# Forming the state update of a gated delta rule from ScalarE's copies instead of VectorE's masked rows

## The chip, the cores and the metric

The kernel runs on the 8 cores of one Trainium2 chip. Every core runs the same program on its own part of the tokens, and the time is the device time in microseconds of the slowest core. A core has TensorE (matrix products into the accumulator memory PSUM), VectorE, ScalarE, GpSimd (which the profile calls POOL) and SyncE with the DMA queues. Each engine takes its instructions in the order of its own list; they wait for each other through semaphores.

## The reference, cut to what matters

The block is an adaptive layer norm, a recurrent mixer and, behind it, six layers of windowed attention and feed-forward. The change touches the recurrence alone, which in the reference is a scan over 2048 tokens, for 8 heads with keys and values of 64:

```python
def step(carry, ins):
    s, mem = carry
    qt, kt, vt, dt, at, bt = ins
    mem = DECAY * mem + dt
    spike = ...                      # (mem > THR), and mem = mem - spike * THR
    alpha = sigmoid(at + asp * spike)
    beta = sigmoid(bt[..., None] + sum(spike * bsp, -1, keepdims=True))
    ...
    s = s * alpha[..., None]
    pred = einsum('bhk,bhkv->bhv', kt, s)
    s = s + (beta * kt)[..., None] * (vt - pred)[:, :, None, :]
    out = einsum('bhk,bhkv->bhv', qt, s)
```

## The kernel before, in words

The recurrence runs in `recurrence()` (from L389). Its 2048 tokens are cut into 16 groups of 128. The spikes of a group come from a chain on VectorE: 32 pairs of a compare (`compare`, L1447) and a scan (`follow`, L1460), each needing the one before. From spikes, projections and norms the engines make the decayed keys, and from these, with small matrix products of 32 by 32 blocks (`matrices`), the matrices that solve 16 tokens at a time. Then 8 steps (`state(g, u)`, two chunks of 8 tokens each) carry the state of 8 heads through the group.

A step before the change: TensorE computes the rows U of the update in PSUM from the value rows and the state (L768, L780), and in the groups that give output also the queries' read of the state, QS (L774). VectorE multiplies U by a mask of the heads, once for each of the two heads that share a quadrant, into `ux` of 128 by 2 x 64 (`u % 4 == 1`, L1469). TensorE multiplies the decayed key rows `kdx` (32 rows, 64 columns) by `ux` (128 columns) in four calls, one for each quadrant of 32 partitions (L789). VectorE adds the result to the state that GpSimd decayed (L1475). In groups with output ScalarE copies U and QS together into `uq` once the mask has been formed (L1159), for the output product (L1000) and the output's sum (L1573). The semaphores are `u_mm`, `ux_ready`, `ds_mm`, `decayed`, `s_ready` and `uq_in`.

The key rows come to `kdx` from a transpose on TensorE (L736) through four instructions of ScalarE (`by_half`, L1164), which count up `drow_in`. Their bank MAT0 is then used for the output matrix bt (L729, `matrices` 33 and 34) and for W (L887, `matrices` 22 and 23), and W becomes the next steps' weights by head (L1203).

The order of each engine is written out as a list of calls `run(part, p + k, u)` in a loop over periods `p`. A period handles one group of every part, each part at its own lead: the spikes of a group are computed three groups ahead of its steps, its matrices one ahead. The first ten groups only build the state. The last six, `gives(g)`, also give output on this core (`output`, one group behind).

Of the kernel before, what the change touches and what calls it, by code (L numbers as in the profile page):

```python
# [8 lines left out]
ALU = mybir.AluOpType  # L9
ACT = mybir.ActivationFunctionType  # L10
# [4 lines left out]
P = 128  # L15
D = 128
H = 8
DK = 64
# [368 lines left out]
def recurrence(nc, s):  # L387
# [18 lines left out]
    with ExitStack() as c:  # L406
# [3 lines left out]
        def full(name, *more):  # L410
# [39 lines left out]
        vbr, kdx = (sb(n, [P, 2, NP, DK]) for n in "vbr kd_rows".split())  # L450
# [6 lines left out]
        ux = sb("ux", [P, 2, DK])  # L457
# [12 lines left out]
                    "tt_mm tt_in tn_in left_mm left_in corner_mm corner_in bt_mm bt_in w_mm wx_ready qx_ready u_mm ux_ready decayed ds_mm s_ready "  # L470
# [42 lines left out]
        with nc.Block() as block:  # L513
# [26 lines left out]
            def _(pool):  # L540
# [152 lines left out]
                for p in range(FIRST_PERIOD, LAST_PERIOD):  # L693
                    run(elements, p, 23)
                    run(state, p - 2, 24)
                    run(elements, p, 22)
                    run(elements, p, 25)
                    run(elements, p, 24)
                    run(state, p - 2, 28)
                    run(elements, p, 33)  # L700
                    run(elements, p, 26)
                    run(elements, p, 28)
                    run(elements, p, 27)
                    run(state, p - 1, 0)
                    run(matrices, p, 5)
                    run(elements, p + 1, 2)
                    run(elements, p + 1, 3)
                    run(state, p - 1, 4)
                    run(matrices, p, 6)
                    run(matrices, p, 33)  # L710
                    run(elements, p + 1, 9)
                    run(state, p - 1, 8)
                    run(elements, p + 1, 13)
                    run(state, p - 1, 12)
                    run(elements, p + 1, 12)
                    run(elements, p + 1, 16)
                    run(elements, p + 1, 15)
                    run(state, p - 1, 16)
                    run(matrices, p, 7)
                    run(elements, p + 1, 4)  # L720
                    run(state, p - 1, 20)

            @block.tensor
            def _(pe):
# [29 lines left out]
                def state(g, u):  # L754
                    t = u // 4
                    n, par = NP * g + t, g % 2
                    opair = NP * outs(g) + t
                    if u % 4 == 0:
# [25 lines left out]
                    elif u % 4 == 2:  # L784
                        if t == 0:
                            pe.wait_ge(q["drow_in"], 4 * g + 4)
                        pe.wait_ge(q["ux_ready"], n + 1)
                        for k in SPREAD:
                            ins = pe.matmul(ps[HALF[k // 2], DS + k % 2, 0:2 * DK], kdx[QUAD[k], par, t, :],  # L789
                                            ux[QUAD[k]].rearrange("p m v -> p (m v)"), start=True, stop=True,  # L790
                                            tile_position=(32 * k, 64 * (k // 2)))
                        ins.then_inc(q["ds_mm"], 1)

                def matrices(g, u):
# [57 lines left out]
                    elif u in (33, 34) and gives(g):  # L852
                        if u == 33:
                            pe.wait_ge(q["drow_in"], 4 * g + 4)
                            pe.wait_ge(q["qa_ready"], outs(g) + 1)
# [23 lines left out]
                    elif u in (22, 23):  # L879
                        if u == 22:  # L880
                            pe.wait_ge(q["corner_in"], g + 1)
                            pe.wait_ge(q["drow_in"], 4 * g + 4)
# [104 lines left out]
                def output(g, u):  # L987
                    if not gives(g):
                        return
                    if u in (0, 1):  # L990
                        if u == 0:
                            if outs(g):
                                pe.wait_ge(q["y_out"], outs(g))
                            pe.wait_ge(q["uq_in"], NP * outs(g) + NP)
# [3 lines left out]
                        for n in share(u, 0, 2, NP):  # L998
                            for k in SPREAD:
                                ins = pe.matmul(ps[QUAD[k], KB, DK * n:DK * n + DK], bt[QUAD[k], outs(g) % 2, n, :],  # L1000
                                                uq[QUAD[k], outs(g) % 2, n, 0:DK], start=True, stop=True,
# [40 lines left out]
                for p in range(FIRST_PERIOD, LAST_PERIOD):  # L1042
                    run(matrices, p - 1, 23)
                    run(elements, p + 1, 2)
                    run(state, p - 2, 30)
                    run(output, p - 2, 0)
                    run(matrices, p, 0)
                    run(state, p - 1, 0)
                    run(output, p - 2, 1)
                    run(matrices, p, 1)  # L1050
                    run(matrices, p, 2)
                    run(state, p - 1, 2)
                    run(matrices, p, 3)
                    run(elements, p + 1, 4)
                    run(elements, p + 1, 5)
                    run(elements, p + 1, 6)
                    run(elements, p + 1, 7)
                    run(state, p - 1, 4)
                    run(matrices, p, 4)
                    run(elements, p + 1, 8)  # L1060
                    run(elements, p + 1, 9)
                    run(elements, p + 1, 10)
                    run(state, p - 1, 6)
                    run(elements, p + 1, 11)
                    run(matrices, p, 5)
                    run(matrices, p, 6)
                    run(state, p - 1, 8)
                    run(output, p - 2, 12)
                    run(fronts, p + 2, 13)
                    run(output, p - 2, 13)  # L1070
# [1496 lines left out]
```

## Time and profile before

| | |
|---|---|
| median of 3 runs | 1505.33 us (1502.02 to 1506.59) |
| the profiled execution | 1506.13 us |
| its span on the slowest core | 1504.3 us (cores 1492.3 to 1504.3) |
| TensorE busy, matmuls | 1193.0 us, 79% |
| VectorE busy | 1170.8 us, 78% |
| ScalarE busy | 868.2 us, 58% |
| GpSimd busy | 716.9 us, 48% |

The busy shares are means over stages that have different limits. The recurrence takes about half of the span; the chain of waits that the profile follows back from the last instruction lies in the attention layers behind it. So the stage of the change is read from views cut to its own stretch: the busy time of each engine there, the waits there, and the timeline of single instructions.

### The profile page before, as it was taken

The page shows a single profiled execution, that of the slowest core. Times are in us where ns is not written, and L with a number is a line of the kernel's source. Part 1 is how long each engine was busy: PE and PEld are TensorE (multiplying, and loading weights), DVE is VectorE, ACT ScalarE, POOL GpSimd, SP SyncE. Part 2 cuts the span into 40 slices and gives each one's busy share as a digit, 9 for nine tenths or more (in the row PEclk, how much of TensorE's full clock was granted, in tenths as well). Part 3 has the DMA queues.
Part 4 walks back from the last instruction along what each step waited for, and adds up shares of the span by engine and source line. Part 5 has one row for each costly group of instructions (what it writes and reads, how often), then busy time and mean ns, then how long its engine had stood idle before and what let it go on. Part 6 is the DMA issues. An engine that isn't in the chain of part 4 may idle for free. (4 is left out here: it accounts for less than half of the span.)

```text
span 1504.3 us, 54277 instructions; the slowest of 8 cores (1492.3 to 1504.3 us)
## 1 busy us (share of the span) xinstructions
PE 1193.0 (79%) x22822; PEld 880.8 (59%) x22822; DVE 1170.8 (78%) x3011; ACT 868.2 (58%) x1817; POOL 716.9 (48%) x687
## 2 busy tenths in 40 slices
PE   4045788888888898988875788888888888898875
PEld 2024666666666677766642466666566566665663
DVE  4668898999889898874225899998799888898871
ACT  4135665555556566664323467777677666776662
POOL 0225676666667776667212444443443444344420
PEclk9556787887878888988767899999999999999995
DMA  2300000000000000000023011131131131211010
GB/s 55 63 0 2 3 4 4 3 4 3 4 3 4 3 4 4 5 4 4 4 78 104 11 29 30 30 104 29 29 103 30 29 104 29 82 50 29 18 41 8
DMA packets 23364, 43.18 MB, mean 29 GB/s; under 512 B 4849, under 2 KB 15537, under 8 KB 22354
## 3 DMA queue, kind: packets, MB, share of 16 engines
q1 hardware_dynamic: 23122, 39.71, 9.0%
q8 instruction: 181, 2.97, 0.8%
q14 instruction: 61, 0.50, 0.1%
HBM read 22.27 MB, written 0.26 MB: 15 GB/s over the span
## 5 line engine op out<-in xcount | busy, mean ns | idle before, releaser
L2063 PE MATMUL ps<-layer_wqkv,xs 128*128 128x512 f32 x392 | 191.7, 617 | 20.9 <-DVE k_parts L2347 6.7
L1460 DVE TENSOR_TENSOR_SCAN ps<-small_consts,ps 128x64 f32<-128x64 f32 x512 | 149.9, 293 | 22.9 <-DVE rc_resets L1414 0.9
L547 POOL TENSOR_TENSOR rc_state_decayed<-rc_state,rc_p 128x256 f32<-128x256 f32 x128 | 92.5, 723 | 88.8 <-DVE rc_state L1475 87.6
L2047 POOL TENSOR_TENSOR pr<-pr,rs 128x1024 f32<-128x1024 f32 x32 | 60.8, 1902 | 133.8 <-DVE rs L2417 133.8
L2063 PEld LDWEIGHTS ps<-layer_wqkv,xs 128*128 128x128 f32 x392 | 70.5, 196 | 87.9 <-issue 86.5
L1447 DVE TENSOR_TENSOR ps<-rc_thresholds,ps 128x60 f32<-128x60 f32 x512 | 112.8, 220 | 10.5
L2258 ACT ACTIVATE pt<-ps 64x512 f32<-64x512 f32 x128 | 75.5, 590 | 58.0 <-PE ps L2126 55.7
L2037 POOL TENSOR_TENSOR qr<-qr,q_parts 128x1024 f32<-128x1024 f32 x32 | 76.6, 2394 | 52.3 <-DVE q_parts L2347 52.3
L2041 POOL TENSOR_TENSOR kr<-kr,k_parts 128x1024 f32<-128x1024 f32 x33 | 77.7, 2355 | 47.9 <-DVE k_parts L2347 47.4
L2114 PE MATMUL ps<-kt,qt 128*64 128x64 f32 x2048 | 69.7, 228 | 29.4 <-DVE qt L2409 15.1
L2210 ACT ACTIVATE squares<-ps 128x1024 f32<-128x1024 f32 x65 | 66.5, 1023 | 41.5 <-PE ps L2063 40.4
L789 PE MATMUL ps<-rc_ux,rc_kd_rows 32*64 32x128 f32 x1024 | 67.2, 332 | 28.4 <-DVE rc_ux L1469 25.8
L2114 PEld LDWEIGHTS ps<-kt,qt 128*64 128x64 f32 x2048 | 66.1, 143 | 38.2 <-issue 38.2
L2020 POOL COPY xs<-xa 64x160 f32<-64x160 f32 x33 | 18.9, 574 | 137.1 <-PE ps L2063 78.2
L2386 DVE TENSOR_REDUCE rn<-squares 128x16 f32<-128x1024 f32 x65 | 78.6, 1209 | 0.0
L1475 DVE TENSOR_TENSOR rc_state<-rc_state_decayed,ps 128x256 f32<-128x256 f32 x128 | 53.0, 414 | 31.0 <-PE ps L789 28.5
L2149 PE MATMUL ps<-ot,layer_wo_pairs 128*128 128x128 f32 x512 | 66.3, 284 | 12.8 <-ACT ot L2267 12.8
L2139 PEld LDWEIGHTS ps<-pt,vs 128*64 128x64 f32 x2048 | 63.9, 141 | 18.6 <-issue 16.2
L2149 PEld LDWEIGHTS ps<-ot,layer_wo_pairs 128*128 128x128 f32 x512 | 62.0, 196 | 16.1 <-ACT ot L2267 15.2
L2139 PE MATMUL ps<-pt,vs 128*64 128x64 f32 x2048 | 68.3, 226 | 1.7 <-ACT pt L2258 1.7
L746 PE MATMUL ps<-conv_out,rc_w 128*128 128x128 f32 x304 | 56.7, 332 | 13.1 <-ACT rc_k_raw L1225 12.8
L1469 DVE TENSOR_TENSOR rc_ux<-ps,small_consts 128x128 f32<-128x128 f32 x128 | 36.4, 284 | 38.0 <-PE ps L780 37.6
(321 smaller groups left out, 3496.1 us busy)
## 6 DMA issues: line engine op xcount, KB each, us to landing
vs<-vs SPq DMA_DIRECT2D x33, 384.0 KB, 3.5
layer_wqkv<-in_wqkv SPq DMA_DIRECT2D x6, 1536.0 KB, 8.2
vs<-vs SPq DMA_DIRECT2D x32, 128.0 KB, 3.4
layer_wo_pairs<-in_wo SPq DMA_DIRECT2D x6, 512.0 KB, 8.2
layer_w<-in_w SPq DMA_DIRECT2D x6, 341.0 KB, 7.3
layer_w<-in_w SPq DMA_DIRECT2D x6, 192.0 KB, 6.7
x_stream<-in_x SPq DMA_DIRECT2D x4, 256.0 KB, 5.8
gate_wff<-in_L_attn_Wff SPq DMA_DIRECT2D x3, 256.0 KB, 4.5
```

The lines of the kernel that those rows point to most:

```text
L547: return pool.tensor_tensor(out, x, y, ALU.mult)
L789: ins = pe.matmul(ps[HALF[k // 2], DS + k % 2, 0:2 * DK], kdx[QUAD[k], par, t, :], ux[QUAD[k]].rearrange("p m v -> p (m v)"), start=True, ...
L1447: dve.tensor_tensor(at_link(k)[:, :, :, 1:], of_block, at_link(k)[:, :, :, 0:1].broadcast_to([P, 2, 2, NTH]), ALU.is_gt).then_inc(q["above ...
L1460: dve.tensor_tensor_scan(links[:, to:to + SCAN], s.ratios, links[:, link(k):link(k) + SCAN], 0.0, ALU.mult, ALU.add).then_inc(q["resets"], 1)
L2037: pool.tensor_tensor(qr[:], qr[:], t2[:], ALU.add).then_inc(q["q_added"], 1)
L2041: pool.tensor_tensor(kr[:], kr[:], t3[:], ALU.add).then_inc(q["k_added"], 1)
L2063: ins = pe.matmul(ps[:, bank0 + m, :], xs[:, j % 2, HALO:HALO + TILE], wqkv[:, l % 2, col + 512 * m:col + 512 * m + 512], start=True, stop ...
L2114: ins = pe.matmul(ps[HALF[k], S0 + f, 64 * m:64 * m + 64], qt[:, m, n, :], kt[:, m, WIN * n:WIN * n + 2 * WIN], start=True, stop=True)
L2139: ins = pe.matmul(ps[HALF[e], O0 + k, 64 * m:64 * m + 64], vs[:, j % 2, 1 - k, DH * (2 * m + e):DH * (2 * m + e) + DH], pt[:, m, 2 * k + e ...
L2149: ins = pe.matmul(ps[:, O0, 0:TILE], wo[:, PLACE[j][0] % 2, m, :], ot[:, m, :], start=(m == 0), stop=(m == PAIRS - 1))
L2258: act.activation(pt[HALF[f], 4 * h:4 * h + 4, :, f, :].rearrange("p m n i -> p (m n) i"), ps[HALF[f], O0 + h, :].rearrange("p (n i) -> p n ...
L2386: dve.tensor_reduce(dst, heads(sq[:, k, :]), AX_X, ALU.add).then_inc(q["ssq"], 1)
```

## The change

The mask on VectorE goes, with the tile `ux` and its semaphore. ScalarE copies U in every group (64 columns, or 128 with QS where there is output) into `uq`, and TensorE multiplies by that copy. The heads are kept apart by the key rows instead: these are evicted from PSUM twice, each time scaled by the mask of one of the two heads of a quadrant, into `kdx` with one more dimension. The update is then eight calls of 64 columns for four of 128. All readers of `drow_in` wait for eight parts. The buffers of `uq` alternate by group, not by output group. The lists of calls on all four engines are new; they start at another point of the period, hold the same calls otherwise, and differ in order.

```diff
-        vbr, kdx = (sb(n, [P, 2, NP, DK]) for n in "vbr kd_rows".split())
+        vbr = sb("vbr", [P, 2, NP, DK])
+        kdx = sb("kd_rows_by_head", [P, 2, 2, NP, DK])
...
-        ux = sb("ux", [P, 2, DK])
...
@@ TensorE, state
-                        if gives(g):
-                            pe.wait_ge(q["uq_in"], opair)
-                            if t == 0:
-                                pe.wait_ge(q["qx_ready"], 2 * outs(g) + 2)
+                        if n:
+                            pe.wait_ge(q["uq_in"], n)
+                        if gives(g) and t == 0:
+                            pe.wait_ge(q["qx_ready"], 2 * outs(g) + 2)
...
                     elif u % 4 == 2:
                         if t == 0:
-                            pe.wait_ge(q["drow_in"], 4 * g + 4)
-                        pe.wait_ge(q["ux_ready"], n + 1)
-                        for k in SPREAD:
-                            ins = pe.matmul(ps[HALF[k // 2], DS + k % 2, 0:2 * DK], kdx[QUAD[k], par, t, :],
-                                            ux[QUAD[k]].rearrange("p m v -> p (m v)"), start=True, stop=True,
-                                            tile_position=(32 * k, 64 * (k // 2)))
+                            pe.wait_ge(q["drow_in"], 8 * g + 8)
+                        pe.wait_ge(q["uq_in"], n + 1)
+                        for j in range(2):
+                            for k in SPREAD:
+                                ins = pe.matmul(ps[HALF[k // 2], DS + k % 2, DK * j:DK * j + DK], kdx[QUAD[k], par, j, t, :],
+                                                uq[QUAD[k], par, t, 0:DK], start=True, stop=True,
+                                                tile_position=(32 * k, 64 * (k // 2)))
                         ins.then_inc(q["ds_mm"], 1)
...
@@ ScalarE
-                    if gives(g) and u % 4 == 2:
-                        act.wait_ge(q["ux_ready"], n + 1)
-                        if outs(g) >= 2 and t == 0:
+                    if u % 4 == 2:
+                        act.wait_ge(q["u_mm"], n + 1)
+                        if g >= 2:
+                            act.wait_ge(q["ds_mm"], NP * (g - 2) + t + 1)
+                        if gives(g) and outs(g) >= 2 and t == 0:
                             act.wait_ge(q["o_in"], outs(g) - 1)
-                        act.activation(uq[:, outs(g) % 2, t, :], ps[:, UQ, 0:2 * DK], ACT.Copy).then_inc(q["uq_in"], 1)
+                            act.wait_ge(q["bu_mm"], outs(g) - 1)
+                        width = 2 * DK if gives(g) else DK
+                        act.activation(uq[:, g % 2, t, 0:width], ps[:, UQ, 0:width], ACT.Copy).then_inc(q["uq_in"], 1)
...
-                    elif 48 <= u < 52:
+                    elif 48 <= u < 56:
+                        j, part = divmod(u - 48, 4)
                         if u == 48:
                             act.wait_ge(q["drow_mm"], g + 1)
-                        by_half(kdx[:, g % 2], q["drow_in"], u - 48)
+                            if g >= 2:
+                                act.wait_ge(q["ds_mm"], NP * (g - 1))
+                        by_half(kdx[:, g % 2, j], q["drow_in"], part, s.head_mask[HALF[part // 2], j:j + 1])
...
@@ VectorE, state
-                    if u % 4 == 1:
-
-                        dve.wait_ge(q["u_mm"], n + 1)
-                        dve.tensor_tensor(ux[:], U.unsqueeze(1).broadcast_to([P, 2, DK]), mask, ALU.mult)\
-                           .then_inc(q["ux_ready"], 1)
-                    elif u % 4 == 3:
+                    if u % 4 == 3:
...
@@ VectorE, a part of the list of calls (before, then after)
-                    run(matrices, p + 1, 4)
-                    run(matrices, p + 1, 33)
-                    run(compare, p + 3, 6)
-                    run(state, p, 5)
-                    run(later, p + 3, 8)
-                    run(later, p + 3, 9)
-                    run(follow, p + 3, 6)
-                    run(compare, p + 3, 7)
-                    run(follow, p + 3, 7)
-                    run(state, p, 7)
...
+                    run(compare, p + 3, 5)
+                    run(later, p + 3, 6)
+                    run(follow, p + 3, 5)
+                    run(compare, p + 3, 6)
+                    run(later, p + 3, 7)
+                    run(later, p + 3, 8)
+                    run(later, p + 3, 9)
+                    run(follow, p + 3, 6)
+                    run(later, p + 3, 10)
+                    run(compare, p + 3, 7)
+                    run(follow, p + 3, 7)
```

## Rows read from the trace of the kernel before

**Rows 1.** Spans and mean granted TensorE clock of the cores: the slowest
```profile
core 6: 1504.3 us, clock 0.862
```

**Rows 2.** Busy time by stretch: length, then each engine's busy us (instructions), TensorE clock
```profile
172.90:543.30 370.40, 319.20 (x9236) 247.17 (x9225) 333.84 (x1334) 212.66 (x547) 253.29 (x257) 0.82 0.01 4
543.30:714.90 171.60, 153.53 (x5129) 122.64 (x5122) 127.90 (x458) 99.76 (x268) 114.78 (x119) 0.87 0.02 4
```

**Rows 3.** Waits from 207.8 to 503.4, eight groups: who for whom, total us, times, longest
```profile
DVE rc_au L1529 <- PE ps L954: 3.4, 6, 1.2
DVE rc_ux L1469 <- PE ps L780: 2.1, 5, 0.8
DVE rc_state L1475 <- PE ps L789: 1.7, 4, 0.8
...
PE ps L789 <- DVE rc_ux L1469: 16.8, 17, 2.2
PE ps L768 <- DVE rc_state L1475: 11.6, 15, 1.4
```

**Rows 4.** VectorE's timeline: start us, us, line, operation
```profile
403.87 0.22 DVE L1447 TENSOR_TENSOR ps<-rc_thresholds,ps 128x60 f32<-128x60 f32 x1
404.00 0.28 DVE L1469 TENSOR_TENSOR rc_ux<-ps,small_consts 128x128 f32<-128x128 f32 x1
404.20 0.28 DVE L1460 TENSOR_TENSOR_SCAN ps<-small_consts,ps 128x64 f32<-128x64 f32 x1
...
424.99 0.22 DVE L1447 TENSOR_TENSOR ps<-rc_thresholds,ps 128x60 f32<-128x60 f32 x1
425.25 0.29 DVE L1460 TENSOR_TENSOR_SCAN ps<-small_consts,ps 128x64 f32<-128x64 f32 x1
```

**Rows 5.** Waits from 543.3 to 670.5, three groups with output
```profile
DVE rc_ux L1469 <- PE ps L780: 5.2, 7, 1.3
DVE rc_au L1529 <- PE ps L954: 3.9, 3, 1.6
DVE rc_state L1475 <- PE ps L789: 3.3, 4, 1.5
...
PE ps L887 <- issue: 4.7, 3, 1.9
PE ps L729 <- issue: 4.1, 5, 1.8
PE ps L789 <- DVE rc_ux L1469: 2.6, 3, 1.3
```

**Rows 6.** ScalarE, instructions grouped, 207.8 to 503.4: form, count | busy, mean ns | idle before
```profile
L1164 ACT ACTIVATE rc_kd_rows<-ps 64x256 f32<-64x256 f32 x32 | 12.1, 378 | 15.6 <-PE ps L736 15.0
L1199 ACT ACTIVATE rc_cross_t<-ps 128x128 f32<-128x128 f32 x8 | 2.2, 275 | 0.8 <-PE ps L729 0.5
```

**Rows 7.** Timeline of VectorE in the last group: two masks
```profile
759.87 0.29 DVE L1469 TENSOR_TENSOR rc_ux<-ps,small_consts 128x128 f32<-128x128 f32 x1 [1.02 <-PE ps L780]
762.23 0.29 DVE L1469 TENSOR_TENSOR rc_ux<-ps,small_consts 128x128 f32<-128x128 f32 x1 [1.02 <-PE ps L780]
```

**Rows 8.** TensorE's timeline, and one grouped row (543.3 to 670.5)
```profile
604.04 0.45 PE L789 MATMUL ps<-rc_ux,rc_kd_rows 32*64 32x128 f32 x8
604.42 0.75 PE L729 MATMUL ps<-rc_p,rc_m 32*32 32x32 f32 x64
...
605.74 0.31 PE L768 MATMUL ps<-rc_vbr,rc_tt 32*32 32x64 f32 x8
605.99 0.43 PE L774 MATMUL ps<-rc_state,rc_q_by_head 64*32 64x64 f32 x16
...
L887 PE MATMUL ps<-rc_tt,rc_kcr 32*64 32x32 f32 x192 | 4.3, 223 | 4.7 <-issue 4.7
```

**Rows 9.** Timelines of ScalarE and TensorE: the key rows' eviction and W's product
```profile
412.53 1.58 ACT L1164 ACTIVATE rc_kd_rows<-ps 64x256 f32<-64x256 f32 x4 [1.64 <-PE ps L736]
...
423.92 1.06 PE L887 MATMUL ps<-rc_tt,rc_kcr 32*64 32x32 f32 x28
```

More of the change, by code:

```diff
@@ L1107, in _ @@
-                    run(fronts, p + 2, 31)
-                    run(state, p - 1, 26)
-                    run(matrices, p, 20)
                     run(matrices, p, 21)
@@ new lines, in _ @@
+                    run(elements, p + 2, 7)
+                    run(state, p, 8)
+                    run(output, p - 1, 12)
+                    run(output, p - 1, 13)
+                    run(matrices, p + 1, 7)
+                    run(matrices, p + 1, 8)
+                    run(state, p, 10)
+                    run(elements, p + 2, 10)
+                    run(output, p - 1, 15)
+                    run(elements, p + 2, 11)
+                    run(output, p - 1, 16)
+                    run(matrices, p + 1, 9)
@@ new lines, in _ @@
+                    run(state, p, 12)
+                    run(fronts, p + 3, 13)
+                    run(output, p - 1, 18)
+                    run(state, p, 14)
+                    run(matrices, p + 1, 11)
+                    run(output, p - 1, 19)
+                    run(matrices, p + 1, 12)
+                    run(matrices, p + 1, 10)
+                    run(matrices, p + 1, 14)
+                    run(matrices, p + 1, 15)
+                    run(fronts, p + 3, 14)
+                    run(state, p, 16)
@@ L1114, in _ @@
+                    run(output, p - 1, 20)
+                    run(state, p, 18)
+                    run(output, p - 1, 21)
+                    run(fronts, p + 3, 23)
+                    run(fronts, p + 3, 24)
+                    run(state, p, 20)
+                    run(matrices, p + 1, 18)
+                    run(matrices, p + 1, 19)
+                    run(state, p, 22)
             @block.scalar
@@ new lines, in _ @@
+                    run(fronts, p + 2, 31)
+                    run(output, p - 1, 3)
+                    run(elements, p + 2, 4)
+                    run(matrices, p + 1, 40)
+                    run(state, p, 6)
+                    run(fronts, p + 3, 1)
+                    run(output, p - 1, 7)
+                    run(elements, p + 2, 11)
+                    run(matrices, p + 1, 41)
+                    run(matrices, p + 1, 9)
+                    run(matrices, p + 1, 42)
+                    run(matrices, p + 1, 43)
@@ new lines, in _ @@
+                    run(matrices, p + 1, 7)
+                    run(state, p, 10)
+                    run(elements, p + 2, 8)
+                    run(matrices, p + 1, 44)
+                    run(output, p - 1, 14)
+                    run(matrices, p + 1, 45)
+                    run(elements, p + 2, 12)
+                    run(output, p - 1, 17)
+                    run(matrices, p + 1, 46)
+                    run(state, p, 14)
+                    run(elements, p + 2, 10)
+                    run(matrices, p + 1, 47)
@@ L1586, in _ @@
                 for p in range(FIRST_PERIOD, LAST_PERIOD):
-                    run(follow, p + 2, 26)
-                    run(state, p - 1, 29)
                     run(compare, p + 2, 27)
+                    run(matrices, p, 22)
                     run(follow, p + 2, 27)
                     run(compare, p + 2, 28)
+                    run(later, p + 3, 1)
                     run(follow, p + 2, 28)
```

316 lines of the change are left out of this document (129 added, 187 removed).

## The prediction

> **What bounds the kernel now.** I read the spans of the cores first: the slowest is core 6 with 1504.3 us, with a mean granted clock of 0.862 of full speed [rows 1]. The profiled execution took 1506.1 us, 1.8 us around that span; the median shown is 1505.3. Then I cut the span at the steps of the recurrence with the view of busy time by stretch [rows 2]. A period handles one group of 8 steps. The first ten groups give no output, 172.9 to 543.3, 370.4 us: **37.0 us a group**. VectorE is busy for 333.8 of it, 33.4 a group, TensorE 31.9, ScalarE 21.3. The next four take 171.6 us, **42.9 us a group**: TensorE 38.4, VectorE 32.0. Behind 714.9 only the last group's steps are left of the recurrence, and the attention layers hold nothing of the change.
>
> The waits say the same. In eight groups of the first kind VectorE waited 7.2 us for its three largest releasers, 0.9 a group, while TensorE waited 28.4 us, 3.6 a group, for VectorE's masked rows and its states [rows 3]. The 2.7 us that still lack to 37.0 (33.4 busy, 0.9 waiting) are mostly short gaps between a compare (L1447) and the scan that needs it (L1460), visible in the timeline [rows 4]. So VectorE sets these periods. In three groups of the second kind the signs turn: VectorE waited 12.4 us for TensorE (4.1 a group), TensorE only 2.6 for VectorE, and it stood another 8.8 us at "issue" [rows 5]. 38.4 busy, 2.9 at issue and 0.9 waiting make 42.2 of 42.9: TensorE sets those.
>
> **The change, part by part.**
> *VectorE's mask goes.* 128 instructions of 0.28 us [rows 4]. What one costs is not its duration, since independent instructions start before the one ahead has ended, but the distance that it adds between its neighbours. From its start to that of its successor it is 0.20 us (404.00 to 404.20), and where it stands among independent instructions it costs that. Where it stands between a compare and its scan it takes the place of a gap: that distance is 0.33 us with it (403.87 to 404.20) and 0.26 without (424.99 to 425.25), so it costs 0.07 [rows 4]. Bounds: 8 x 0.07 = 0.6 and 8 x 0.20 = 1.6 us a group. Two of the eight places of the old list lie inside a compare/scan pair (steps 2 and 7), six don't: 6 x 0.20 + 2 x 0.07 = 1.3.
>
> *The new list of VectorE's calls* is as full otherwise, but puts 35 of the 64 compare/scan transitions of a group without output back to back, where 32 were. Each bare transition gives back the 0.13 us that a filler hides (403.87 to 404.00 is all that the compare itself holds of those 0.26 [rows 4]): 3 x 0.13 = 0.4. The wait ahead of the mask (2.1 us in eight groups [rows 3], 0.26 each) goes with it, and I let half return as a wait ahead of the state: 0.13. The au addition (L1529), for which VectorE waited 3.4 us in eight groups, 0.4 each, now stands behind two more compares and scans; I count half, 0.2. Net per VectorE-bound group: 1.3 - 0.4 + 0.13 + 0.2 = **1.2 us**; ends 0.2 (0.6 - 0.4) and 2.3 (1.6 + 0.26 + 0.4). Ten groups: **12 us**, ends 2 and 23.
>
> *ScalarE's copy.* In the groups with output the copy of 128x128 exists; the ten others get 80 copies half as wide. The nearest row is 275 ns for 128x128 from PSUM [rows 6]: at most 0.275 x 8 = 2.2 us a group, and I take 0.25 each, 2.0. The key rows are evicted twice, four instructions more of 378 ns, 1.5 us [rows 6]. ScalarE goes from 21.3 to 24.8 of 37.0 us, and from 24.9 (99.8 / 4) to 26.4 of 42.9 [rows 2]. Its cover is that it idles 12 us and more; queued behind a copy that waits for TensorE are the sigmoids and exponentials that VectorE and GpSimd wait for. Between those ends (nothing, 1.5 + 2.0 a group on the path) I take nothing. The copy is now a link of the step's loop in the mask's place. In the last group, where nothing else runs, a step takes 2.36 us (759.87 to 762.23), 0.29 of them the mask [rows 7]; a copy of 275 ns changes nothing, so 0 for the tail, ends -0.5 and +1 us (8 steps by 0.1). Elsewhere a step has 4.6 us.
>
> *TensorE's update.* Four calls of 128 columns (8 load and matmul pairs in the trace) become eight of 64 columns (16 pairs). Eight pairs now take 0.38 us from their start to the next instruction's (604.04 to 604.42). Two rows bound a pair of the new form: L887 has the same weights (32x64) and 32 columns, 192 pairs in 4.3 us, 22 ns each; L768 has 64 columns on narrower weights, 8 in 0.25 us (605.74 to 605.99), 31 ns each [rows 8]. So 16 pairs are 0.35 to 0.50 us, a difference of -0.03 to +0.12. I take 0.42, near both, +0.04 a step, 0.3 us a group. In the first ten groups TensorE's 3.6 us of waiting cover it; without them it would be 3 us in all. In the four TensorE-bound groups it counts, against 0.9 us of waiting for the mask that may go (2.6 / 3 [rows 5]): -0.6 each, **-2 us**, ends -5 (0.9 + 0.03 x 8 each) and +4 (0.12 x 8 each, no wait saved).
>
> One rule speaks against the change. The row gives 22 ns a pair for weights of 64 columns. The Trainium skill, TensorE: Matmul & The Clock Gate, LDWEIGHTS, says that a weight load takes its column count divided by 1.2, in ns, whatever the rows: 53 ns for each, and twice as many loads of the same width would add 0.43 us a step, an estimate by that page. The trace has loads of that width 22 ns apart, so it does not bear that out where the tiles alternate; what would follow if they didn't is the second rival.
>
> *The waits moved.* Every step's U now waits for the copy of the step before; the update ahead of it in TensorE's list waits for the same copy, so it adds nothing. The key rows' readers now wait for eight parts. ScalarE ends the fourth 1.6 us after the first starts; eight are 3.2, and the product that reads them (L887) starts at 423.92, 9.8 us after the fourth ended (412.53 + 1.58) in that group [rows 9]: hidden without output. Rotating the lists' starting points moves no lead between groups. No DMA is added.
>
> Sum: 1506.1 - 12 - 2 = 1492.1; against the median, 0.8 lower, 1491.3. I say **1492**, own range 1485 to 1499.
>
> **The rivals.**
> *A. VectorE's gain turns into waiting.* The matrices' serial chain and the lists' order set the period, and the saved slots become waits for TensorE. For it: VectorE already waits 0.9 us a group, and gaps of 0.13 us swallow fillers. Against it: TensorE waits four times as much. At the low ends, 2 from the ten groups and 0 from the four: 1503.
> *B. The update pays per pair.* If a pair costs what it costs today, 0.38 / 8 = 47 ns [rows 8], 16 take 0.75 us, +0.375 a step, 3.0 us a group. Against TensorE's 3.6 us of slack this just hides in ten groups, but in the six with output (the four above and the two that run out behind them) TensorE sets the time, and it is 18 us: -12 + 18 = +6, **1511, slower**. By the Trainium skill's LDWEIGHTS section it would be 0.43 a step, much the same. For it: a weight load per pair and the same row groups used twice in turn. Against it: L887's 22 ns. It decides from 12 / 48 = 0.25 us a step.
> *C. The new order packs better.* High end of the ten groups, 23, and 5 in the output groups: 1477. For it: removable waits for au and mask. Against it: three transitions more are bare.
> *D. The mask only filled gaps:* 8 x 0.07 a group, 6 us, and no more: 1500. The change then doesn't do what its words say, freeing VectorE. Against it: six of eight places.
>
> **Chances.** Forecast 0.50, A 0.18, B 0.14, C 0.12, D 0.06. A measurement of this kernel can tell 0.3%, 4.5 us, from no change: the bounds are 1500.8 and 1509.8. Faster: nearly all of the forecast, C, half of D, together 0.66; within: A and rests 0.19; slower: B with a little of A, 0.15. The range that leaves out two in ten goes from 1482 (most of C inside its upper half) to 1508 (part of B out).
>
> **What would show it.** In the trace after, no group "rc_ux"; VectorE 126 instructions a group and busy 31.1 of some 35.8 us in the ten groups; TensorE's waits for states stay; ScalarE 24.8 busy. The update's 16 pairs in about 0.42 us at full clock: 0.6 or more means B. If VectorE's waits rise from 0.9 to over 2 us a group, A. If groups with output get longer than 42.9 while the others shrink, the update or the eight-part wait is at fault. A recurrence that ends later than 770 makes the prediction wrong outright.

## The result, and the profile after

The changed kernel takes **1523.35 us** (median of 4 runs, 1522.61 to 1524.11); beside it the kernel before took 1505.96. The ratio is 1.0122, with a 95% interval from 1.009 to 1.0154. It is some 18 us slower, where 1492 was forecast, with a range up to 1508. Here and below a cost in us is the ratio's distance from 1 times 1505, since before was not equally fast in all comparisons: over the undisturbed runs alone, which the ratios use, its median was 1504.7 us beside e1 to e4, 1503.6 beside e5 to e8 and 1509.8 beside e9 to e12. An interval is some 3 to 7 us to either side.

The spans of the cores, with the granted clock; the slowest is now core 2:

```profile
core 1: 1520.1 us, clock 0.853
core 2: 1522.3 us, clock 0.854
...
core 7: 1507.9 us, clock 0.864
```

The forecast cut the recurrence in stretches [rows 2]. The same view of the kernel after, on core 2: the ten groups without output, three of those with output, and the last part, where the next group's work runs out (columns as in [rows 2]).

```profile
172.90:553.60 380.70, 324.88 (x9919) 255.51 (x9920) 333.47 (x1256) 247.67 (x670) 242.83 (x258) 0.80 0.02 4
553.60:690.60 137.00, 121.14 (x3947) 97.03 (x3944) 101.77 (x383) 88.63 (x226) 86.10 (x91) 0.86 0.02 4
690.60:789.00 98.40, 86.04 (x2756) 69.16 (x2756) 24.49 (x58) 38.46 (x105) 37.65 (x46) 0.69 0.02 4
```

The first line is the surprise. VectorE has 78 instructions less than in [rows 2] and is busy as long, 333.5 us against 333.8, in a stretch 10 us longer.

One core's stretches hold that core's luck, so I also took the start of every step's state sum (L1480; L1475 before) from the traces of all 8 cores. This is the mean length of a group in us, for this kernel and for those of the experiments. The last column is the sum, from group 1's first state sum to the last one of all, less that of before. It rests on one execution of each kernel, in which the cores lie 3 to 5 us apart (standard deviation), so a sum is good to 2 to 4 us.

| kernel | groups 1-6 | 7-9 | 10-12 | 13 | 14 | 15 (7 steps) | sum, less before |
|---|---|---|---|---|---|---|---|
| before | 36.8 | 37.2 | 42.4 | 37.3 | 34.3 | 22.1 | 553.2 |
| after | 37.5 | 39.5 | 43.9 | 39.8 | 33.2 | 22.6 | +17.9 |
| e3 no mask, old lists | 37.4 | 37.6 | 42.2 | 37.0 | 34.2 | 17.7 | -0.9 |
| e5 no mask, new lists | 37.7 | 38.0 | 40.6 | 39.1 | 31.4 | 19.3 | -1.7 |
| e9 e5 and evictions, copies | 37.8 | 39.1 | 42.1 | 38.0 | 30.9 | 17.9 | +4.3 |
| e12 e5 and split | 37.4 | 38.3 | 43.6 | 41.0 | 32.0 | 18.4 | +8.3 |
| e6 after without the link | 37.8 | 38.9 | 43.3 | 40.1 | 31.9 | 18.3 | +10.4 |
| e4 after, plain evictions | 37.6 | 39.1 | 42.8 | 40.1 | 33.0 | 23.7 | +15.1 |
| e7 before, split | 36.9 | 37.8 | 44.0 | 41.8 | 35.2 | 20.4 | +10.8 |
| e10 less TensorE | 36.5 | 37.7 | 43.1 | 37.1 | 35.0 | 18.7 | -0.8 |
| e11 e10 and no mask | 36.8 | 38.2 | 43.6 | 37.1 | 34.5 | 18.0 | +2.4 |

So the 18 us lie in the recurrence: 4.5 in groups 1 to 6, 6.9 in 7 to 9, 4.6 in 10 to 12, 2.6 in 13, and nothing lasting in the last two.

Who waits for whom has changed too. Waits in six groups without output, core 2, 211.66 to 435.98 (total us, times, longest), to be held against [rows 3]; first VectorE's, then TensorE's:

```profile
DVE rc_state L1480 <- PE ps L789: 8.9, 13, 2.8
DVE rc_au L1534 <- PE ps L954: 0.9, 1, 0.9
...
PE ps L789 <- ACT rc_u_and_q_state L1163: 12.2, 12, 1.7
PE ps L767 <- ACT rc_w_by_head L1210: 6.7, 6, 1.1
PE ps L767 <- DVE rc_state L1480: 6.0, 6, 1.7
PE ps L736 <- ACT rc_kcr L1168: 5.9, 6, 1.0
```

VectorE waited 1.7 us for the update's product in eight groups before, now 8.9 in six. Over groups 1 to 9 and all 8 cores its waits of every kind (of 0.15 us and more) rose from 1.0 to 2.3 us a group. Three of TensorE's four releasers are ScalarE, which stands in none of [rows 3]. Of the groups with output, 554.91 to 690.63, on the same core:

```profile
DVE rc_state L1480 <- PE ps L789: 15.1, 11, 3.0
DVE rc_au L1534 <- PE ps L954: 6.3, 3, 3.8
...
PE ps L729 <- issue: 7.1, 7, 1.7
PE ps L789 <- ACT rc_u_and_q_state L1163: 3.2, 4, 1.5
```

### The profile page after: what moved, and what is told of

Read it like the earlier page. It is cut to its first block and busy times, and to the rows that moved or that the text cites. A ratio compares the mean times of both kernels' runs of the same rounds, so it can differ in the third digit from the quotient of the medians.

```text
span 1522.3 us, 56527 instructions; the slowest of 8 cores (1507.9 to 1522.3 us)
## 1 busy us (share of the span) xinstructions
PE 1203.9 (79%) x23846; PEld 896.2 (59%) x23846; DVE 1158.2 (76%) x2883; ACT 917.3 (60%) x1961; POOL 701.6 (46%) x687
## 5 line engine op out<-in xcount | busy, mean ns | idle before, releaser
L547 POOL TENSOR_TENSOR rc_state_decayed<-rc_state,rc_p 128x256 f32<-128x256 f32 x128 | 81.5, 636 | 153.1 <-DVE rc_state L1480 151.9
L1480 DVE TENSOR_TENSOR rc_state<-rc_state_decayed,ps 128x256 f32<-128x256 f32 x128 | 53.5, 418 | 96.3 <-PE ps L789 83.3
L1163 ACT ACTIVATE rc_u_and_q_state<-ps 128x64 f32<-128x64 f32 (+1 forms) x128 | 31.1, 243 | 127.5 <-PE ps L779 126.5
L789 PE MATMUL ps<-rc_u_and_q_state,rc_kd_rows_by_head 32*64 32x64 f32 x2048 | 70.0, 260 | 29.9 <-ACT rc_u_and_q_state L1163 27.8
L2111 PE MATMUL ps<-kt,qt 128*64 128x64 f32 x2048 | 69.6, 228 | 29.2 <-DVE qt L2406 15.1
L2207 ACT ACTIVATE squares<-ps 128x1024 f32<-128x1024 f32 x65 | 66.5, 1024 | 42.9 <-PE ps L2060 41.8
L2111 PEld LDWEIGHTS ps<-kt,qt 128*64 128x64 f32 x2048 | 66.1, 143 | 37.3 <-issue 37.3
L789 PEld LDWEIGHTS ps<-rc_u_and_q_state,rc_kd_rows_by_head 32*64 32x64 f32 x2048 | 50.6, 159 | 52.2 <-ACT rc_u_and_q_state L1163 33.6
```

The costliest lines, as they stand in the source:

```text
L547: return pool.tensor_tensor(out, x, y, ALU.mult)
L789: ins = pe.matmul(ps[HALF[k // 2], DS + k % 2, DK * j:DK * j + DK], kdx[QUAD[k], par, j, t, :], uq[QUAD[k], par, t, 0:DK], start=True, sto ...
L2111: ins = pe.matmul(ps[HALF[k], S0 + f, 64 * m:64 * m + 64], qt[:, m, n, :], kt[:, m, WIN * n:WIN * n + 2 * WIN], start=True, stop=True)
L2207: act.activation(sq[:, k, :], two(QK0), ACT.Square).then_inc(q[("q_squared", "k_squared")[k]], 1)
```

## The experiments

**Each half of the change on the other's lists.** e1 puts the changed arithmetic on the old lists, e2 the old arithmetic (mask back, copy out) on the new ones.

```
e1: ScalarE:  run(matrices, p - 1, 51) becomes 51, 52, 53, 54, 55
    VectorE:  run(state, ..., 1), 5, 9 ... 29 (the masks) removed
e2: ScalarE:  run(matrices, ..., 52 to 55) removed
    VectorE:  run(state, ..., 1), 5, 9 ... 29 set in, 3 to 11 calls ahead of each state sum
```

> The changed arithmetic (copy and masked key rows on ScalarE, no mask on VectorE) with the lists of the kernel before; the four further evictions of the key rows stand behind the fourth. Theory L (the new order of the calls costs what was lost: VectorE waits 1.5 us a group for the update's products where it waited 0.3, and its short instructions beside GpSimd's take 0.9 us a group more): this runs at 1490 to 1500 us, the 12 us predicted or most of them are there. Theory Q (the arithmetic itself costs it: the copy stands in ScalarE's queue behind key rows of 0.47 us each, 3.8 us a group for 1.6, and TensorE and the step wait for it): 1515 to 1530, like the changed kernel.

> The arithmetic of before with the new lists; the eight masks stand on VectorE as many calls ahead of their state sums as before. Theory L: 1520 to 1535 us, since the order costs 17 us and the masks come on top. Theory Q: 1500 to 1512, as before, since nothing of the step hangs on ScalarE.

They took 1580.57 us (ratio 1.05, 1.0459 to 1.0541) and 1581.59 (1.0509, 1.048 to 1.0538). Either half alone is four times as bad as both together, which none of the four ranges had: groups 1 to 12 took 40 to 49 us. So a list has to fit its arithmetic, and an addition to an unfit list is no price. e2 in particular says nothing on the order by itself: where its masks stand was my choice, and VectorE waited 6.0 us a group for U ahead of them (groups 1 to 9, all cores).

**The mask alone.** e3 is the kernel before, and e5 the changed lists, with the mask taken away. The update multiplies a tile of zeros, `ux`, so nothing waits between U and the update, the state carries no update, and the rest of the work is the same. e5 thus has neither the link of the copy, nor the four more evictions, nor the eight calls.

```
e3: -  dve.tensor_tensor(ux[:], U..., mask, ALU.mult).then_inc(q["ux_ready"], 1)
    -  pe.wait_ge(q["ux_ready"], n + 1)
    +  pe.wait_ge(q["u_mm"], n + 1)
e5: the same arithmetic, with the lists of the changed kernel less run(matrices, p, 52 to 55)
```

> The kernel before with VectorE's mask left out (the update multiplies by a tile that stays zero, so the state is only decayed; the waits for the mask become waits for the product ahead of it). It prices the mask alone. By my sum, 1.3 us and a wait of 0.26 in ten groups and 0.9 in the others: 1486 to 1492 us. If the mask only filled gaps of VectorE or another engine is as late: 1500 or more.

> The same kernel without a mask, whose update multiplies by zeros (what the first run of this kind left out, on the lists of before, took 1506), with the new lists on all engines: no mask, no copy in the step's loop, four evictions, four calls of 128 columns. It holds everything fixed but the order. Theory L (order): 1518 us or more, close to the changed kernel. Theory Q (the copy in the loop, the further evictions and calls): 1495 to 1508.

e3: 1505.95 us, ratio 1.0004 (0.9987 to 1.002). e5: 1505.03, 1.0004 (0.9988 to 1.0021). **The mask is worth nothing, on either list, and the new order costs and gives nothing by itself.** The table says more. Groups 1 to 9, where I had expected the gain, took 4.6 us more in e3 and 7.5 in e5, and both get it back later: e5 in the groups behind, e3 4.4 us in the last group, where a step is U, update, state and nothing else. There the link's absence shows. VectorE's timeline in e3's last group, core 0, at full clock:

```profile
757.53 0.42 DVE L1474 TENSOR_TENSOR rc_state<-rc_state_decayed,ps 128x256 f32<-128x256 f32 x1 [1.62 <-PE ps L789]
759.58 0.42 DVE L1474 TENSOR_TENSOR rc_state<-rc_state_decayed,ps 128x256 f32<-128x256 f32 x1 [1.62 <-PE ps L789]
```

A step of 2.05 us, against 2.36 between two masks in [rows 7]. Seven such steps save 2.2 of the 4.4 us. The rest goes with the clock: in the last group it was granted 0.84 of full speed in e3 (mean of the cores), 0.67 before. In the busy groups the gain turns over. Waits in e3's six groups from 208.44 to 434.42, core 2:

```profile
DVE rc_au L1528 <- PE ps L954: 4.9, 4, 1.7
DVE rc_state L1474 <- PE ps L789: 3.3, 6, 1.1
...
PE ps L768 <- DVE rc_state L1474: 18.0, 11, 2.9
```

TensorE's wait for the state went from 11.6 us in eight groups [rows 3] to 18.0 in six, though the mask ahead of it is gone. VectorE arrives at the sum no earlier. One reason stands in VectorE's own rows, grouped by shape. First before (core 6, 210.11 to 432.19), then e3 (core 2, as above), then after (core 2, 211.66 to 435.98); count | busy, mean ns:

```profile
L1406 DVE SCALAR_TENSOR_TENSOR rc_thresholds<-rc_bounds_of,rc_thresholds 128x448 f32<-128x448 f32 x12 | 7.3, 612 | 0.0
L1409 DVE TENSOR_TENSOR rc_bounds_of<-rc_bounds_of 128x192 f32<-128x192 f32 x12 | 4.2, 351 | 0.2
L1409 DVE TENSOR_TENSOR rc_bounds_of<-rc_bounds,rc_bounds_of 128x64 f32<-128x64 f32 x12 | 2.7, 228 | 0.2
```

```profile
L1407 DVE SCALAR_TENSOR_TENSOR rc_thresholds<-rc_bounds_of,rc_thresholds 128x448 f32<-128x448 f32 x12 | 10.0, 835 | 0.0
```

```profile
L1419 DVE TENSOR_TENSOR rc_bounds_of<-rc_bounds_of 128x192 f32<-128x192 f32 x12 | 11.1, 925 | 0.6
L1419 DVE TENSOR_TENSOR rc_bounds_of<-rc_bounds,rc_bounds_of 128x64 f32<-128x64 f32 x12 | 9.5, 790 | 0.0
```

An instruction of 228 ns lasts 790 once the list has moved. These read their inputs in SBUF, and they are long when GpSimd works beside them. VectorE and GpSimd after, core 2:

```profile
388.77 1.26 DVE L1419 TENSOR_TENSOR rc_bounds_of<-rc_bounds,rc_bounds_of 128x64 f32<-128x64 f32 x1
```

```profile
388.67 1.26 POOL L547 TENSOR_TENSOR rc_kb<-rc_kn,rc_eb 128x512 f32<-128x512 f32 x1
```

VectorE's ends 0.1 us after GpSimd's. The Trainium skill, SBUF — State Buffer, Who interferes with whom, states that a VectorE instruction with two inputs in SBUF contends with a GpSimd instruction that reads SBUF, and that the order of issue decides which of them is blocked; these rows agree, 1.26 us behind GpSimd's start against 0.23 in the mean before.

Two sums over groups 1 to 9 and all 8 cores tell where the mask's 1.3 us went. One is the excess of VectorE's instructions that touch SBUF alone (duration less the shortest of the same tiles and shape in any of these kernels; nine tenths of it stands in instructions that overlap one of GpSimd): 3.1 us a group before, 3.6 in e3, 4.5 in e5 and 3.9 after. The other is VectorE's waits: 1.0 us a group before, 2.1 in e3, 1.5 in e5, 2.3 after. So e3 gained 1.1 us of waits and 0.5 of long instructions, 1.6 in all, for 1.3 taken away, and its groups are 0.5 longer. On the old lists the gain turned mostly into waiting, on the new ones mostly into time beside GpSimd.

**The split of the update.** e7 splits it in the kernel before, e12 in e5.

```
-  for k in SPREAD:
-      ins = pe.matmul(ps[HALF[k // 2], DS + k % 2, 0:2 * DK], kdx[QUAD[k], par, t, :],
-                      ux[QUAD[k]].rearrange("p m v -> p (m v)"), ...)
+  for j in range(2):
+      for k in SPREAD:
+          ins = pe.matmul(ps[HALF[k // 2], DS + k % 2, DK * j:DK * j + DK], kdx[QUAD[k], par, t, :],
+                          ux[QUAD[k], j, :], ...)
```

> The kernel before with each update call of 128 columns split into two of 64 on the same weights: the pairs of the changed kernel, nothing else of it. Rival B (47 ns a pair): 1515 to 1525. By the term in my sum, +0.04 us a step, and by the changed kernel's trace (16 pairs in 0.39 us): 1504 to 1510.

> The kernel without masks on the new lists, with four evictions a group (1505.0 us), with one thing more: the update in eight calls of 64 columns for four of 128. It leaves out the mask: the update multiplies by a tile of zeros. If a split costs by itself what it cost on the old lists, 1517. If the new lists hide it (TensorE stands 3.7 us at issue in ten groups there, against 11.0 on the old ones), 1505 to 1508, and the 13 us between that kernel and the changed one without the link belong to ScalarE's evictions.

e7: 1516.54 us, ratio 1.0083 (1.0062 to 1.0104), **12.5 us** for the split alone. e12: 1520.55 us, ratio 1.0066 (1.0039 to 1.0094) against e5's 1.0004, 9.3 us. By the table the price is paid in groups 10 to 13, 9.3 of 10.8 us in e7 and 10.9 of 10.0 in e12 against e5; the groups without output hide it. Yet the products themselves take no longer. TensorE's timeline in e7, core 1:

```profile
681.89 0.46 PE L790 MATMUL ps<-rc_ux,rc_kd_rows 32*64 32x64 f32 x16
682.28 0.49 PE L746 MATMUL ps<-rc_aus,rc_wad 65*128 65x128 f32 x2
```

16 pairs in 0.39 us up to the next instruction, where [rows 8] has eight in 0.38. Over the 256 updates of groups 10 to 13 on all cores the median is 0.39 as well, for 0.38 before. What grew first of all is "issue", the time in which TensorE stands and no semaphore explains it. Group 13 of e7 (core 1, 673.54 to 714.81), and that of before (core 6, 674.49 to 710.77):

```profile
PE ps L729 <- issue: 4.1, 3, 1.5
PE ps L774 <- issue: 2.0, 1, 2.0
```

```profile
PE ps L774 <- issue: 1.3, 1, 1.3
...
PE ps L729 <- issue: 0.7, 1, 0.7
```

As the mean over 8 cores, the issue time of the whole recurrence from 210 us on rose by 11.2 us in e7 (28.7 to 39.9), and by 11.6 in e12 against e5 (17.6 to 29.2). That looks like the whole price, but only by its size: 5.4 of e7's 11.2 lie in groups 1 to 9, which grew by 2.3, and 5.4 in groups 10 to 13, which grew by 9.3. In the kernel pair e9 and e6 it rose by only 0.9 (19.1 to 20.0) with a cost of 6 by the table and 13 by the ratios.

The traces show what these stalls are. The page of the profile lists DMA queues; queue 8 is of the kind "instruction", with packets of 16384 bytes. First before, then e7 (packets, MB, share of 16 engines):

```profile
q8 instruction: 181, 2.97, 0.8%
```

```profile
q8 instruction: 189, 3.10, 0.8%
```

Every kernel with the split has 189, every one without it 181 (180 in e10 and e11, which leave 96 pairs out). The split adds 2048 loads and products: one packet for 256. (181 times 256 is 46336, and TensorE's loads and products before are 45644.) The stalls follow the same step. Busy time by stretch before, core 6, from the end of one stall to the end of the next, then all of groups 10 to 13 before (core 6) and in e7 (core 1), columns as in [rows 2]:

```profile
698.60:702.00 3.40, 2.14 (x127) 1.56 (x127) 0.82 (x3) 1.05 (x4) 3.40 (x4) 1.00 0.02 5
713.00:720.80 7.80, 7.19 (x252) 5.30 (x253) 2.52 (x7) 3.30 (x9) 4.11 (x6) 0.78 0.02 5
```

```profile
545.62:710.77 165.15, 149.13 (x4950) 119.19 (x4946) 123.41 (x441) 97.82 (x259) 113.44 (x116) 0.88 0.02 4
```

```profile
542.95:714.81 171.86, 150.49 (x5238) 122.79 (x5234) 121.63 (x441) 97.71 (x259) 113.13 (x116) 0.87 0.02 4
```

127 + 127 instructions between two stalls are one packet's, 252 + 253 two packets'. Counted over the recurrence on all cores, 235 of 239 issue stalls over 0.3 us before, and 287 of 295 in e7, end 1.2 to 1.7 us after a packet of queue 8 has landed; of TensorE's other waits before, 34 of 374 do. In the recurrence the packets never start less than 3.2 us apart. In groups 10 to 13 they start 4.2 us apart in the mean, before as in e7, and there are two more of them in e7 (41 for 39): 8.4 of the 9.3 us. The time for 256 of TensorE's instructions hardly moves with the split there: 4.20 us before and 4.21 in e7, 4.11 in e5 and 4.17 in e12, 4.19 in e9 and 4.13 in e6, 4.17 after. In groups 1 to 9 it is 5.1 before and 4.8 in e7, so the supply has room. So in the groups with output TensorE runs close to the rate at which its instructions arrive (13 of 39 packets there before, 16 of 41 in e7, end a stall), and the split adds 5% to their number. That the stalls wait for packets is shown; that the number alone makes the price, without columns, fits but is not shown: no kernel tests it, and e10, with 1% fewer, took 4.29 us for 256.

**Evictions and link.** e9 is e6 with the update in four calls of 128 columns: new lists, eight masked evictions and copies in every group, no split, no link. e6 is the changed kernel with the update on zeros, so it doesn't wait for the copy. e4 is the changed kernel whose evictions don't scale by the mask. e8 is e1 with the copy made by VectorE.

```
e4: -  by_half(kdx[:, g % 2, j], q["drow_in"], part, s.head_mask[HALF[part // 2], j:j + 1])
    +  by_half(kdx[:, g % 2, j], q["drow_in"], part)
e6: -  pe.wait_ge(q["uq_in"], n + 1)        and  uq[QUAD[k], par, t, 0:DK]
    +  pe.wait_ge(q["u_mm"], n + 1)         and  zu[QUAD[k], :]
e9: e6 with  pe.matmul(ps[..., 0:2 * DK], kdx[QUAD[k], par, 0, t, :], zu[QUAD[k], :], ...), once for each k
e8: +  dve.tensor_copy(ux[:], U).then_inc(q["ux_ready"], 1)    at the place of the old mask
```

> The changed kernel whose eight evictions of the key rows are plain copies (both heads then get both heads' keys, which leaves out the mask). They should take 0.38 us for 0.47, 0.7 us a group less on ScalarE. Theory Q: TensorE waits less for the copy behind them, 5 to 12 us less than the changed kernel. Theory L: within 3 us of it.

> The changed kernel with its update multiplying by zeros instead of by ScalarE's copy, which it no longer waits for (the copies are still made, and the next step's product still waits for them; the update itself is left out of the result). Theory Q, in its part that the copy comes late on ScalarE (TensorE waited 12 us in six groups for it): 5 to 15 us less than the changed kernel's 1523. Theory L: TensorE is held elsewhere instead, 1519 to 1525.

> The changed arithmetic on the lists of before (1581 us in the first try) with one thing put back: VectorE, not ScalarE, makes the copy that the update waits for, 64 columns in the place of the mask of 128; key rows masked at eight evictions and eight calls of 64 columns stay. If the copy's place behind ScalarE's queue made those 75 us: 1500 to 1520. If the four further evictions, 0.47 us each and all at one place, made them: 1550 to 1580.

> The changed kernel's lists, its eight masked evictions of the key rows a group and its copies of U, but neither the link (the update multiplies by a tile of zeros, which waits for no copy) nor the split: the update is four calls of 128 columns again. It lies between two kernels measured: the one without masks on the new lists with four evictions a group (1505.0 us) and the changed one without the link (1518.0 us). If the split is what costs on the new lists as it did on the old ones (12.5 us there), this one takes 1505 to 1508, and the four more evictions are nearly free. If ScalarE's four more and dearer evictions (3.8 us a group instead of 1.6) are what costs, it takes 1514 to 1518 and the split is free where the lists mix small products in. An even share gives 1511.

e4: 1520.72 us, ratio 1.0098 (1.0067 to 1.013). e6: 1518.03, 1.0097 (1.0069 to 1.0124). e9: 1512.35, 1.0011 (0.9983 to 1.0039). e8: 1566.78, 1.0385 (1.0351 to 1.042); 17 us below e1, so most of e1's 75 is not the copy's engine but evictions and split in lists that don't suit them. e9's median lies between its two ranges, and beside its own before on the side of the split; e6 lies at the edge of its first range.

From e5 to e9 the evictions and copies come in: 1.1 us by the ratios, 6.0 by the table. From e9 to e6 the split: 13 and 6.2. From e6 to the changed kernel the link: 3.8 and 7.5. The ratios of e9 were taken beside a before that was itself 6 us slower than beside e5 and e6. A measure that moves less is the mean of all 8 cores' spans over the same runs, less that of before beside them: e5 +1.7, e9 +3.5, e6 +12.9, each to about 2 us; the changed kernel's four runs lie 16.7 above the one profiled execution of before. It gives 1.8 for evictions and copies, 9.4 for the split and some 4 for the link. So the split is the largest part by two measures of three, by itself on two lists (e7, e12) and here; the other two are a few us each and can't be told apart.

The table also tells where. Of the 11.3 us in groups 1 to 9, e5 has 7.5 already, the evictions and copies add 4.4, split and link nothing. In groups 10 to 13 e5 is 3.6 us shorter than before; evictions and copies take that back, the split adds 5.6 and the link 1.6. The link's other 4.3 us are the last group's return from 18.3 to 22.6, where before has 22.1: the mask was a link as well. Half of that is seven steps of 2.37 for 2.06 us, the rest the granted clock (0.82 of full speed in e6, 0.65 after).

ScalarE becomes a releaser by the evictions and copies more than by the link. TensorE waited for it 0.2 us a group before (groups 1 to 9, all cores), 1.2 in e5, 3.6 in e9, 3.6 in e6 and 4.0 after; VectorE waited 1.0, 1.5, 2.2, 2.3 and 2.3 us a group in all. In e6 the update doesn't wait for the copy, and the waits stand elsewhere (core 2, 211 to 436):

```profile
DVE rc_state L1482 <- PE ps L790: 12.2, 16, 3.1
PE ps L730 <- ACT rc_cross_t L1207: 9.0, 6, 1.5
PE ps L768 <- ACT rc_w_by_head L1211: 6.8, 6, 1.1
```

How it happens is seen at 377 us, core 2 after:

```profile
377.13 2.44 ACT L1168 ACTIVATE rc_kd_rows_by_head<-ps,small_consts 64x256 f32<-64x256 f32 x5
379.60 0.60 ACT L1232 ACTIVATE rc_k_raw<-ps 128x512 f32<-128x512 f32 x1
380.23 0.63 ACT L1234 ACTIVATE rc_k_squares<-rc_k_raw 128x512 f32<-128x512 f32 x1
380.88 0.47 ACT L1168 ACTIVATE rc_kd_rows_by_head<-ps,small_consts 64x256 f32<-64x256 f32 x1
381.38 0.22 ACT L1163 ACTIVATE rc_u_and_q_state<-ps 128x64 f32<-128x64 f32 x1
```

```profile
381.65 0.46 PE L789 MATMUL ps<-rc_u_and_q_state,rc_kd_rows_by_head 32*64 32x64 f32 x16 [1.69 <-ACT rc_u_and_q_state L1163]
```

A masked eviction takes 0.47 to 0.49 us, not the 0.378 of a plain one [rows 6]. Eight are 3.8 us a group, and the copy that the step waits for (381.38) stands in ScalarE's list behind six of them and two instructions on the keys: TensorE stood 1.69 us there.

**Who sets the groups?** e10 is the kernel before with six of L965's eight pairs a group left out, e11 is that and e3 at once.

```
-  for m in share(u, 6, 2, M):
+  for m in (M - 1,) if u == 7 else ():
```

> The kernel before with less work on TensorE: three of the four write-gate products of L965 in each group are left out (six of eight load and matmul pairs, some 1.2 us of TensorE time in each of 16 groups), so its output isn't the reference's. It asks who sets the ten groups without output. If VectorE does, as I forecast, they stay at 36.8 us and only the four with output shrink: 1501 to 1503. If TensorE does, all shrink by about 1.2 us: 1487. If each waits for the other in turn, something between, 1495.

> Both at once: the kernel before with the three write-gate products left out and without VectorE's masks (the update multiplies by a tile of zeros). The mask alone was worth nothing (1505.95 us). If it is worth nothing because TensorE sets the time, then with TensorE relieved it is worth its forecast: this kernel is 8 to 12 us below the one with the products alone left out. If it is worth nothing because the slots that it frees fill with stretches beside GpSimd, it stays within 3 us of that kernel.

e10: 1503.68 us, ratio 0.9968 (0.9943 to 0.9992), 4.8 us less. e11: 1508.17, 0.9991 (0.9946 to 1.0035). The busy time of TensorE on the profile's page, 1193.0 us before, in e10:

```profile
PE 1174.8 (78%) x22726; PEld 861.5 (58%) x22726; DVE 1172.7 (78%) x3011; ACT 870.4 (58%) x1817; POOL 714.5 (48%) x687
```

18 us less, and little came of it. By the table groups 1 to 6 lost 0.3 us each, groups 7 to 9 got 0.5 and 10 to 12 0.7 longer, and the clearest change is the last group's, where nothing was left out to speak of. Had VectorE and TensorE bound the time together, relieving both should have given more than relieving one; e11 gave 1.4 us, less than e10. So neither VectorE's nor TensorE's busy time sets these groups, alone or together, as far as some 4 us can tell.

**Not tried.** Two kernels would test the reading of the split: the kernel before with four more calls of 8 columns each (instructions almost without columns), which by this reading costs what e7 does, and the split with a quadrant's two calls one behind the other, which costs no less.

## Why the prediction was wrong, point by point

- *VectorE sets the ten groups.* This reading failed, and with it the main term, -12 us. Its busy 33.4 of 37.0 us was right as a number. e3 took the masks away and the groups 1 to 9 grew by 4.6 us in all. I had worked out the mask's distance to its neighbours, but had taken it that a slot freed is time gained. What took its place in e3: 1.1 us a group of waits and 0.5 of long instructions beside GpSimd.
- *The new list's three bare transitions, and the waits put back (-0.4, +0.13, +0.2).* The sizes don't matter beside what happened: VectorE's waits for the update went from 1.7 us in eight groups to 8.9 in six. Over the whole kernel the order as such costs nothing (e5 against e3), though groups 1 to 9 are 3 us longer by it and groups 10 to 14 shorter.
- *ScalarE's copies and evictions at nothing.* Failed, moderately. The cover was counted as idle time, 12 us a group. But ScalarE's results queue behind whatever it has begun: TensorE's waits for it went from 0.2 to 4.0 us a group. An eviction with the mask takes 0.47 us, where I had read 0.378 from the plain one. Evictions and copies cost 1 to 6 us, some 3 of them by the masked form (e4, within the uncertainty), and the copy as a link 4 to 7.
- *The tail at 0.* Right: a step at full clock takes 2.37 us on core 5 (770.05 to 772.42) against 2.36 [rows 7], and group 15 takes 22.6 against 22.1.
- *TensorE's burst, 0.42 us.* The burst is 0.39, if anything shorter than forecast, and the term, -2 us, failed all the same, the worst after the mask: the split costs 9 to 13 us. I had priced it by the array's time. The "issue" that I had counted as 2.9 us of a group [rows 5] was for the most part the wait for instruction packets, and 512 instructions more are two packets more in groups 10 to 13, where packets start 4.2 us apart.
- *Rival A (the gain turns into waits) and rival B (the update pays per pair).* A said 1503 and holds for the mask, in its mechanism too: in e3 and e5, 1505 to 1506, the gain became waits and long instructions. C, at 1477, is out, and so is D: the mask was worth less than its 6 us. B said +18 in the six groups with output. It has the place right, groups with output and not the others, and the size nearly (12.5), but not the mechanism: 16 pairs take 0.39 us, not 0.75, and the stalls that grew wait for instruction packets. The Trainium skill, TensorE: Matmul & The Clock Gate, LDWEIGHTS, would make each of 16 loads of 64 columns 53 ns, 0.85 us in a row; the bursts of e7 and of the changed kernel don't bear that out where the quadrants alternate. Joined, A and B as they stood would have given 1503 + 18 = 1521, close to 1523, but partly by luck, since they hold nothing of ScalarE's part. The forecast took each rival alone, though they exclude each other in nothing.
- *The signs named ahead.* "VectorE's waits over 2 us a group: A" came true: 2.3 after, 2.1 in e3. "A recurrence that ends later than 770" did too: core 2's last state sum starts at 789.2. VectorE's 31.1 busy of 35.8 us became 33.3 of 38.1 (core 2). "Groups with output get longer" came true, and e7 says that it is the update, in the main, though "while the others shrink" did not. "0.6 us or more means B" stayed silent at 0.39 while the split cost 12.5 us: the burst was the wrong place to look.

What stays open: whether instructions without columns cost the same as the split's; what does set groups 1 to 9, where neither engine's busy time nor the supply of instructions does so alone; and how the rest divides between link, evictions and their masked form.

## What to carry to other kernels

An engine that is busy 90% of a period, with few waits, is not yet its bound in a loop where four engines hand work to each other every few microseconds: take the work out alone (here a tile of zeros) before building a change on it. Before splitting an instruction, count what it adds to the engine's list in the densest stretch, and look at the queue that brings the list: in the groups with output 256 instructions took 4.2 us with the split and without it, and a split priced by its burst alone looked free. And when work moves to an idle engine as a link of a loop, read what is in that engine's list just ahead of the link, not its idle share.

## What the runs showed of the hardware that was not expected

- 128 x 8 load and matmul pairs more, with the same number of columns and the same burst (0.39 against 0.38 us), cost 12.5 us, some 12 ns a pair on average, nearly all of it in groups 10 to 13.
- TensorE's instructions came in packets of 16384 bytes, one for 256 loads and products, in the recurrence never less than 3.2 us from start to start. 235 of its 239 issue stalls over 0.3 us before ended 1.2 to 1.7 us after such a packet had landed. Where TensorE was densest, 256 instructions took 4.1 to 4.3 us in nine of the kernels here, and two packets more took 9.3 us (e7).
- A VectorE instruction of 128x64 elements from SBUF took 0.23 us in the mean before and 1.26 beside a GpSimd instruction.
- ScalarE's eviction of 64x256 from PSUM took 0.47 us with a scale for each partition, 0.38 without.
- A step that is all chain took 2.37 us at full granted clock and 3.15 (786.07 to 789.22, core 2 after) at half (1.2 GHz), in a stretch in which TensorE did little but the chain, 4.43 us busy of 6.31. Whether the last group falls into that decides some 5 us on a core: group 15 took 18.0 us on two cores of the changed kernel and 20.9 to 25.3 on six.
